# Causal self-attention in a decoder layer: mask and maximum in one VectorE operation, scores handed over by half groups

**Profiler page.** How to read it: one execution, slowest core, us unless ns; L and a number is a source line. 1 busy time by engine, 2 the same in 40 slices (tenths; PEclk the granted TensorE clock), 3 DMA queues, 4 the chain that set the end, 5 groups by cost and what they waited for, 6 DMA issues and landing times. The chain is left out here.

```text
span 1456.1 us, 29418 instructions
## 1 busy us (share of the span) xinstructions
PE 1384.2 (95%) x10002; PEld 1095.5 (75%) x10042; DVE 977.8 (67%) x1953; ACT 808.8 (56%) x2099; POOL 499.5 (34%) x802
## 2 busy tenths in 40 slices
PE   6899999999999998959999999999995999999998
PEld 5788888888888886559999999999994444444443
DVE  4555556565566654348767776777664899999995
ACT  3566666666666666434344434443441666666665
POOL 4777777777777775200000000000000111111110
PEclk9899999999999999979999999999998999999999
DMA  6656766666666667176755665556534411122211
GB/s 205 162 150 162 179 171 168 160 167 167 167 167 167 163 173 202 50 207 196 225 198 178 197 211 186 176 194 213 177 101 134 161 67 65 65 71 80 65 65 44
DMA packets 110376, 220.43 MB, mean 151 GB/s; under 512 B 12832, under 2 KB 44048, under 8 KB 110320
## 3 DMA queue, kind: packets, MB, share of 16 engines
q1 hardware_dynamic: 110320, 219.70, 52.9%
HBM read 132.61 MB, written 28.31 MB: 111 GB/s over the span
## 5 line engine op out<-in xcount | busy, mean ns | idle before, releaser
L375 ACT ACTIVATE sa_probs<-sa_scores,sa_neg_max 112x224 f32<-112x224 f32 x256 | 118.8, 464 | 121.6 <-DVE sa_neg_max L500 121.6
L290 POOL TENSOR_TENSOR sa_probs<-sa_probs,sa_rsums 112x896 f32<-112x896 f32 x64 | 107.6, 1681 | 110.3 <-DVE sa_rsums L505 110.3
L43 POOL TENSOR_TENSOR rs_tmp<-mean_var,newton 112x2 f32<-112x2 f32 x32 | 6.3, 196 | 389.8 <-DVE mean_var L1218 384.2
L509 DVE COPY sa_probs_t<-sa_turned 112x336 f32<-112x336 f32 x128 | 64.2, 502 | 110.2 <-PE sa_turned L692 110.2
L1623 ACT ACTIVATE ff_gate<-ff_gate_psum,ff_scale_gate 128x512 f32<-128x512 f32 x112 | 74.4, 688 | 99.4 <-PE ff_gate_psum L1822 92.1
L1822 PE MATMUL ff_gate_psum<-ff_gate_w,ff_y_t 128*128 128x512 bf16 x421 | 110.9, 383 | 6.2 <-DMA ff_up_w<-w_ternary 4.8
L1828 PE MATMUL ff_up_psum<-ff_up_w,ff_y_t 128*128 128x512 bf16 x448 | 115.9, 381 | 0.0
L43 POOL TENSOR_TENSOR tile_tmp<-tile_mean_var,tile_newton 128x1 f32<-128x1 f32 x28 | 5.3, 189 | 316.2 <-DVE tile_mean_var L1668 257.6
L692 PE MATMUL sa_turned<-identity,sa_probs 112*112 112x112 f32 x768 | 97.4, 263 | 10.8 <-ACT sa_probs_t L384 8.2
L1344 PE MATMUL ca_bank<-ca_pt_hi,ca_ctx_hi 125*128 125x224 f32 x384 | 106.2, 276 | 1.5 <-DVE ca_pt_lo L1263 1.5
L1848 PE MATMUL ff_down_psum<-ff_down_w,ff_h_t 128*128 128x512 bf16 x435 | 102.0, 383 | 4.7 <-ACT ff_h_t L1633 2.0
(11 more groups left out here) (184 smaller groups left out, 4350.3 us busy)
## 6 DMA issues: line engine op xcount, KB each, us to landing
sa_stacked<-sa_parts SPq DMA_DIRECT2D x512, 112.0 KB, 2.3
ca_ctx_t_raw<-in_context_t SPq DMA_DIRECT2D x32, 750.0 KB, 8.1
ca_ctx_raw<-in_context SPq DMA_DIRECT2D x32, 750.0 KB
sa_w_raw<-in_w_pieces SPq DMA_DIRECT2D x16, 768.0 KB, 5.2
ca_w_piece<-in_w_pieces SPq DMA_DIRECT2D x16, 768.0 KB, 5.0
x_in<-in_x SPq DMA_DIRECT2D x16, 448.0 KB, 4.0
sa_x_res<-in_x SPq DMA_DIRECT2D x16, 448.0 KB, 4.7
x<-sa_x_out SPq DMA_DIRECT2D x16, 448.0 KB, 5.7
```

The lines of the kernel that those rows point to most:

```text
L290: nc.gpsimd.tensor_tensor(probs[gp][:, :, 0:2 * T], probs[gp][:, :, 0:2 * T], late, ALU.mult)
L375: nc.scalar.activation(probs[gp][:, h, 0:2 * T], scores[0:T, h, 0:2 * T], ACT.Exp, bias=neg_max[gp][:, G + h:G + h + 1], accum_out=sums[gp ...
L509: nc.vector.tensor_copy(probs_t[gp][:, h, :], turned[1][0:T, 0:3 * T]).then_inc(turned_dve, 1)
```

**Old kernel.**

- time, median of 3 runs: 1456.59 us (1455.49 to 1458.06)
- the profiled execution: 1457.89 us, span 1456.1 us
- TensorE (PE) busy: 1384.2 us, 95%
- VectorE (DVE) busy: 977.8 us, 67%
- ScalarE (ACT) busy: 808.8 us, 56%
- GpSimd (POOL) busy: 499.5 us, 34%
- granted TensorE clock, mean: 0.979

**Task.**

```python
q, k = rope(q), rope(k)
scores = einsum('bhqd,bhkd->bhqk', q, k) / sqrt(32)
scores = where(causal, scores, -1e9)
probs = softmax(scores, axis=-1)
attn = einsum('bhqk,bhkd->bhqd', probs, v)
x = x + attn @ w_out
```

**Modification.** The mask product on TensorE goes; q·k starts the PSUM bank. VectorE adds the mask to a block of scores, multiplies by -1, writes the block back to its place in PSUM and takes the minimum (the negated maximum), in one operation for each block, two blocks for each head. ScalarE's exponentials take the negated scores with scale -1. Scores, maxima and exponentials are handed over by halves of a group (two heads); the first half's scores of a group are issued within the slot before, and its maxima stand in VectorE's queue ahead of that slot's reciprocals. A one-column memset stands ahead of each half's maxima.

```diff
             def exponentials(g, gp, h):
-                if h == 0:
-                    act.wait_ge(max_ready, g + 1)
+                act.wait_ge(max_ready, 4 * g + h + 1)
                 nc.scalar.activation(probs[gp][:, h, 0:2 * T], scores[0:T, h, 0:2 * T], ACT.Exp,
-                                     bias=neg_max[gp][:, G + h:G + h + 1], accum_out=sums[gp][:, G + h:G + h + 1])
+                                     scale=-1.0, bias=neg_max[gp][:, G + h:G + h + 1],
+                                     accum_out=sums[gp][:, G + h:G + h + 1])
...
-                if h == G - 1:
+                if h % 2:
                     last.then_inc(exp_ready, 1)
...
-            def maxima(g, gp):
-                dve.wait_ge(scores_psum, g + 1)
-                nc.vector.tensor_reduce(neg_max[gp][:, G:2 * G], scores[0:T, :, 0:2 * T], AX_X, ALU.max, negate=True)
-                nc.vector.tensor_reduce(neg_max[gp][:, 0:G], scores[0:T, :, 2 * T:3 * T], AX_X, ALU.max,
-                                        negate=True).then_inc(max_ready, 1)
+            def maxima(g, gp, half):
+
+                dve.wait_ge(scores_psum, 2 * g + half + 1)
+                nc.vector.memset(next_half[:, 2 * gp + half:2 * gp + half + 1], 0.0)
+                for h in (2 * half, 2 * half + 1):
+                    for block, rows, n in ((scores[0:T, h, 0:2 * T], mask[:], G + h),
+                                           (scores[0:T, h, 2 * T:3 * T], mask[:, T:2 * T], h)):
+                        last = nc.vector.tensor_tensor_reduce(block, block, rows, -1.0, -MASKED, ALU.add, ALU.min,
+                                                              neg_max[gp][:, n:n + 1])
+                    last.then_inc(max_ready, 1)
...
             def reciprocal_sums(g, gp):
-                dve.wait_ge(exp_ready, g + 1)
+                dve.wait_ge(exp_ready, 2 * g + 2)
...
+                    if here and s == 0:
+                        maxima(4 * b, 0, 0)
                     if here:
-                        maxima(4 * b + s, s % 2)
+                        maxima(4 * b + s, s % 2, 1)
...
                     if prev:
                         turn_probs(4 * b + s - 1, (s + 1) % 2, 3)
+                    if here and s < NG - 1:
+                        maxima(4 * b + s + 1, (s + 1) % 2, 0)
                     if here:
                         reciprocal_sums(4 * b + s, s % 2)
...
-            def group_scores(b, c):
+            def half_scores(b, c, half):
...
-                else:
-                    pe.wait_ge(exp_ready, g)
-                for h in range(G):
-                    mm(scores[0:T, h, T:3 * T], identity_bf[:], mask_bf[:], start=True, stop=True,
-                       skip_group_check=True)
+                if not (isinstance(g, int) and g == 0):
+                    pe.wait_ge(exp_ready, 2 * g + half - 1)
+                for h in (2 * half, 2 * half + 1):
                     q, k = stacked[c // 2][:, h, 0, c % 2, :], stacked[c // 2][:, h, 1, c % 2, :]
-                    mm(scores[0:T, h, 0:2 * T], q[:, T:2 * T], k, start=False, stop=True, skip_group_check=True)
+                    mm(scores[0:T, h, 0:2 * T], q[:, T:2 * T], k, start=True, stop=True, skip_group_check=True)
...
                 if here:
-                    group_scores(b, 0)
+                    half_scores(b, 0, 0)
+                    half_scores(b, 0, 1)
...
                     turn_probs(4 * b - 1, 1, 3)
+                if here:
+                    half_scores(b, 1, 0)
                 if ahead:
                     project_qk(b + 1, 1, 1)
...
                 if here:
-                    group_scores(b, 1)
+                    half_scores(b, 1, 1)
```

More of the change, by code:

```diff
@@ L81, in self_attention @@
         identity, x_in, y, bn, mean_var, rstd, rs_tmp, newton = norm
-        identity_bf = sb("identity_bf", [T, T], BF16)
         mask = sb("mask", [T, 2 * T], F32)
-        mask_bf = sb("mask_bf", [T, 2 * T], BF16)
         cos = sb("cos", [128, 2 * S], F32)
@@ L108, in self_attention @@
         minus_one = sb("minus_one", [T, 2, 1], F32)
+        next_half = sb("next_half", [T, 4], F32)
         w_abs = [sb(f"w_abs{n}", [128, 3], F32) for n in range(2)]
@@ L127, in self_attention @@
         folded_ready = sem("folded_ready")
-        consts_ready = sem("consts_ready")
         w_hi_ready = sem("w_hi_ready")
@@ L371, in exponentials @@
             def exponentials(g, gp, h):
-                if h == 0:
-                    act.wait_ge(max_ready, g + 1)
+                act.wait_ge(max_ready, 4 * g + h + 1)
                 nc.scalar.activation(probs[gp][:, h, 0:2 * T], scores[0:T, h, 0:2 * T], ACT.Exp,
-                                     bias=neg_max[gp][:, G + h:G + h + 1], accum_out=sums[gp][:, G + h:G + h + 1])
+                                     scale=-1.0, bias=neg_max[gp][:, G + h:G + h + 1],
+                                     accum_out=sums[gp][:, G + h:G + h + 1])
                 last = nc.scalar.activation(probs[gp][:, h, 2 * T:3 * T], scores[0:T, h, 2 * T:3 * T], ACT.Exp,
-                                            bias=neg_max[gp][:, h:h + 1], accum_out=sums[gp][:, h:h + 1])
-                if h == G - 1:
+                                            scale=-1.0, bias=neg_max[gp][:, h:h + 1],
+                                            accum_out=sums[gp][:, h:h + 1])
+                if h % 2:
                     last.then_inc(exp_ready, 1)
@@ L542, in body @@
                     dve.wait_ge(const_in, 32)
-                    nc.vector.tensor_copy(identity_bf[:], identity[0:T, 0:T]).then_inc(consts_ready, 1)
-                    nc.vector.tensor_copy(mask_bf[:], mask[:]).then_inc(consts_ready, 1)
                     split_weights(0)
@@ L662, in project_out @@
                     last.then_inc(o_psum, 1)
-            def group_scores(b, c):
+            def half_scores(b, c, half):
                 g = 4 * b + c
-                if c % 2 == 0:
+                if c % 2 == 0 and half == 0:
                     pe.wait_ge(stack_loaded[c // 2], 256 * b + 256)
-                if isinstance(g, int) and g == 0:
-                    pe.wait_ge(consts_ready, 2)
-                else:
-                    pe.wait_ge(exp_ready, g)
-                for h in range(G):
-                    mm(scores[0:T, h, T:3 * T], identity_bf[:], mask_bf[:], start=True, stop=True,
-                       skip_group_check=True)
+                if not (isinstance(g, int) and g == 0):
+                    pe.wait_ge(exp_ready, 2 * g + half - 1)
+                for h in (2 * half, 2 * half + 1):
                     q, k = stacked[c // 2][:, h, 0, c % 2, :], stacked[c // 2][:, h, 1, c % 2, :]
-                    mm(scores[0:T, h, 0:2 * T], q[:, T:2 * T], k, start=False, stop=True, skip_group_check=True)
-                    last = mm(scores[0:T, h, 2 * T:3 * T], q[:, 0:T], k[:, 0:T], start=False, stop=True,
+                    mm(scores[0:T, h, 0:2 * T], q[:, T:2 * T], k, start=True, stop=True, skip_group_check=True)
+                    last = mm(scores[0:T, h, 2 * T:3 * T], q[:, 0:T], k[:, 0:T], start=True, stop=True,
                               skip_group_check=True)
@@ L762, in body @@
                     turn_probs(4 * b, 0, 3)
+                    half_scores(b, 2, 0)
                 if before:
@@ L773, in body @@
                 if here:
-                    group_scores(b, 2)
+                    half_scores(b, 2, 1)
                 if ahead:
@@ L796, in body @@
                     turn_probs(4 * b + 1, 1, 3)
+                    half_scores(b, 3, 0)
                 if last:
@@ L810, in body @@
                 if here:
-                    group_scores(b, 3)
+                    half_scores(b, 3, 1)
                 if ahead:
@@ L859, in causal_mask @@
     m = np.where(np.arange(T)[None, :] > np.arange(T)[:, None], np.float32(MASKED), np.float32(0))
-    return np.concatenate([m, m], axis=1).astype(np.float32)
+    return np.concatenate([np.zeros_like(m), m], axis=1).astype(np.float32)
 KT = 125
```

**After the run.** Change in run time: +0.47%.

The changed kernel took 1463.7 us (median of 13 runs, 1459.72 to 1471.3) against 1457.85 us before in the same comparison (13 runs, 1455.09 to 1460.59): ratio of the means 1.0047, 95% interval 1.0032 to 1.0062. It is slower by some 0.5%, and in this comparison its runs lie further apart. The profiled execution took 1466.27 us, span 1464.4 us; the granted TensorE clock, 0.977 on the mean, is that of before (0.979), and between 100 and 500 us, within self-attention, it was 1.00 in both.

A forecast was written before the change was run, and what follows sets the result against it. TensorE was taken to bound self-attention: 1.4 us gained per batch less 0.8 us of waits leaves 0.6 us, about 9 us over 16 batches, from 1457.85 us to 1448 us, range 1435 to 1467.

The forecast's parts named there:

- TensorE sets the pace: Self-attention stage: no product had an idle gap over 400 us, so work taken from TensorE shortens the kernel unless another engine binds.
- The mask product is worth 0.09 us a head, 1.4 us a batch, 23 us in all: TensorE, self-attention: removing it gives 0.09 us a head by column share, 0.36 us per group of four, 23 us over 64.
- TensorE waits 0.8 us a batch, 0.35 us for the work bank twice and 0.1 us in the first slot: Self-attention: only two heads of scores cover the PSUM bank's hand-over, so waits take 0.8 of the 1.4 us gained per batch.
- VectorE's work per group, 2.2 to 2.6 us: Combined operations on 224 (391 ns) and 112 elements (270 ns): up to 2.6 us per group, some 2.2 with overlap.
- The strongest way to the other side that the prediction named: VectorE's combined operation much over 391 ns or draining separately: waits 2.2 us a batch, 1469 us; slower by over 0.2%, chance 0.30.
- What stands ahead in VectorE's queue delays the bank: Half the combined work precedes the reciprocal and the rotary or residual operation freeing a PSUM bank; waits of 0.35 us twice a batch.

**Why the prediction was wrong.**

The prediction was 1448 us, faster; the change made the kernel slower, 1463.7 us against 1457.85. The main cause is the hand-over by halves, and in it mostly the order of TensorE's products. With the mask on VectorE but whole groups handed over at the slot's start the kernel took 1447.16 us; with halves handed over and the mask left on TensorE it took 1468.57 us. The change joins a part that gains 10 us to a part that loses more than that.

- **TensorE sets the pace: right.** A steady batch of the kernel with only the mask moved was shorter by 0.73 us, with VectorE's busy time up by 46 us in all (1023.8 against 977.8).
- **The mask product is worth 0.09 us a head, 1.4 us a batch, 23 us in all: wrong, and the largest error of the sum.** It was taken by its share of the streamed columns, 224 of 560. Removed, it gave 0.05 to 0.06 us: a head took 0.26 us before and 0.20 to 0.21 after, 0.9 us a batch. Of that a cast of ScalarE in slot 0, which the mask products had covered, takes back 0.17 us, so a steady batch with only the mask moved gained 0.73 us, 0.046 us a head and 11.7 us over 256 heads. What is left of a head keeps the spacing of its two weight loads, which begin 0.10 us apart; the mask's load had added 0.05. The Trainium skill, page "TensorE: Matmul & The Clock Gate", section "Back-to-back issue gap", says that in a stream of loads and products the spacing is set by both, not by the columns alone. The trace agrees: 0.20 us for a head whose 336 columns would stream in 0.15 us at the rate of the products of 512 columns (0.45 ns a column).
- **TensorE waits 0.8 us a batch, 0.35 us for the work bank twice and 0.1 us in the first slot: right in size.** The bank waits measured 0.31 and 0.22 us, the one in the first slot 0.17. From the last projection product to the bank's return pass 1.47 us (the attention products that follow it begin at 333.05, the refill at 334.52): the rotary operation, the shuffle and the hand-overs. The attention products take 0.71 us of that, four heads of scores 0.85, two heads 0.45. With four heads the wait is gone; with two it is there even when VectorE is idle ahead of the rotary operation. In a kernel with the transfers of the queries and keys issued earlier and the first half's maxima put back behind the reciprocals in VectorE's queue, moving the first halves of groups 1 and 3 back to their slot's start, and nothing else, brought the time from 1456.95 to 1446.34 us and a batch from 35.01 to 34.33 us. These 10.6 us are the largest part of the 16.5 us between the changed kernel and the one with whole groups. The 0.68 us a batch hold a little more than the two waits, 0.53 us; the products right behind the waits were later by some 0.1 us more. That the sum of 0.8 us fits is in part luck: the two bank waits came out shorter than forecast, and the first slot and these products make up for it.
- **VectorE's work per group, 2.2 to 2.6 us: right** (eight operations took some 2.4 us). The strongest way to the other side that the prediction named was an operation much over 391 ns or a drain of the accumulator. The operation on 224 elements took 415 ns on the mean. The drain is there, 141 ns as an instruction of its own, but it overlaps the next operation, and the time was lost elsewhere. The Trainium skill states, on the page "VectorE: DVE Perf Modes", section "Two Vector instructions with no wait between them", that an operation that also writes out its accumulator is two instructions; the trace agrees.
- **What stands ahead in VectorE's queue delays the bank: wrong; it delays the reciprocals.** The rotary operation began 0.11 us after the attention products, with the first half's maxima ahead of it (333.05 to 333.16) and behind it alike. The reciprocals came 0.95 us later in slot 1, GpSimd passed that on through its queue, and TensorE waited 0.2 us for its result two slots later, for which the prediction counted nothing. With the maxima of the first half behind the reciprocals again the kernel took 1457.62 us, 6.1 us less, and a batch 34.97 us in place of 35.25.
- **Not seen: the transfers of the queries and keys of groups 2 and 3.** The first half of group 2 asks for their tile 2.2 us earlier in the batch and meets its last transfers. The profile shows 5.5 us of waits in place of 1.1, and a delayed transfer now lengthens the batch by a microsecond or so. With the transfers 2 us earlier the kernel took 1460.66 us, 3.0 us less. Whether these delays make the wider spread of the times isn't shown: a kernel with the transfers early and the maxima put back spread as widely (1452.29 to 1463.53 us).

So the step that failed is the price of the mask product, 0.9 us a batch in place of 1.4, and with it two costs that stood at nothing. With 0.9 us the prediction's own 0.8 us of waits would have left 0.1 us a batch, under 2 us in all, in place of its 9. The kernel became slower by the wait for GpSimd, 0.2 to 0.3 us a batch or some 4 us, and by the transfers, some 3 us.

The separate parts do not add up exactly: the gain of 10 us and the loss of 10.8 us would give some 1458 us, not 1463.7. The traces show where the two parts meet. With the mask gone from TensorE a half has 0.45 us of scores to cover the waits in place of 0.55: the bank waits are 0.31 and 0.22 us in the changed kernel and 0.21 and 0.12 us with halves and the mask on TensorE. There the wait for GpSimd doesn't occur either.

**What to carry to other kernels.**

Before work is taken out of an engine that never idles, look at what that work covers: here four heads of scores hid the 1.47 us in which another engine gives a PSUM bank back, and splitting them in two opened a wait that stayed when VectorE's other work was moved out of the way. The price of a short matmul in a stream is what the spacing of products and weight loads shows, not its share of the columns. When a consumer is moved earlier, look at everything it waits for, transfers too: what landed a little ahead of the old place is late at the new one.

**What the runs showed of the hardware that was not expected.**

- A 112x224 bf16 product with its weight load cost 0.05 to 0.06 us between float32 products, although 224 columns take 0.10 us at the rate of the products of 512 columns (0.45 ns a column). Without it a head kept to the spacing of its two weight loads, 0.10 us each.
- The issue of one of the transfers of queries and keys takes about 0.6 us; in the changed kernel 7 of 464 of them between 75 and 620 us took over 1.3 us, the longest 2.05, and before it was 9, the longest 2.15. Yet between 75 and 560 us TensorE waited 3.1 us for them in the changed kernel and not at all before, where the tile is asked for 2.2 us later.
- The combined add, multiply and minimum took 415 ns on the mean for 224 elements and 315 for 112 (309 to 435 in all), written back to PSUM, with the accumulator's read beside it; eight of them in some 2.4 us.
